# Expert stage: an image's tokens and combine rows in four buffers instead of two

**Trace summary.** The page is one execution under the profiler, slowest core; times in us unless marked ns, Lnnn a source line. Parts: engine busy times, 40 slices in busy tenths (PEclk is TensorE's granted clock), DMA queues, the critical chain, the costliest instruction groups (busy, mean ns, idle before and its releaser), DMA issues.

```text
span 1130.7 us, 21748 instructions
## 1 busy us (share of the span) xinstructions
PE 1086.5 (96%) x7803; PEld 318.6 (28%) x7804; DVE 623.4 (55%) x1765; ACT 1026.2 (91%) x1127; POOL 130.8 (12%) x137
## 2 busy tenths in 40 slices
PE   3499999999999999999999999999999999999998
PEld 3122222222222222222222222222222222233333
DVE  8423465646464737374646465554646542476865
ACT  1299999999999999999999999999999999976654
POOL 3304011111111110102010101010101101000000
PEclk9899999999999999999999999999999999999999
DMA  2523131314141414241423232232323136049895
GB/s 55 128 59 67 55 85 46 88 41 109 30 119 31 107 43 105 46 105 46 104 46 95 56 94 56 74 76 66 84 58 76 42 85 152 16 136 241 236 246 164
DMA packets 73794, 100.78 MB, mean 89 GB/s; under 512 B 17276, under 2 KB 30076, under 8 KB 73660
## 3 DMA queue, kind: packets, MB, share of 16 engines
q1 hardware_dynamic: 71404, 98.73, 34.6%
q10 hardware_dynamic: 1776, 0.24, 0.1%
q0 software_dynamic: 480, 0.06, 0.1%
HBM read 57.67 MB, written 40.37 MB: 87 GB/s over the span
## 4 chain that ended last, share of the span: by engine, by line
PE 77%; ACT 10%; issue 6%; DVE 3%; DMA 2%; SPq 0%; ACTq 0%; POOL 0%; DVEq 0%; POOLq 0%
PE psum L1653 37%; PE psum L1637 21%; ACT probs L1369 10%; PE psum L1706 4%; PE psum L1730 4%; PE psum L743 2%; DMA m_cT<-cT_d 2%; PE psum L731 1%; PE psum L747 1%; PE psum L767 1%; PE psum L772 1%; PE psum L737 1%; PE psum L753 1%; PE psum L1716 1%; DMA x_d<-x2T 0%
## 5 line engine op out<-in xcount | busy, mean ns | idle before, releaser
L1369 ACT ACTIVATE probs<-psum 128x1024 f32<-128x1024 f32 x1024 | 941.1, 1241 | 26.5 <-PE psum L1637 26.4
L1653 PE MATMUL psum<-probs,VA 128*32 128x512 f32 x4096 | 547.0, 606 | 1.9 <-ACT probs L1369 0.4
L1637 PE MATMUL psum<-QA,KA 54*128 54x512 bf16 x2048 | 331.6, 385 | 8.4 <-issue 3.6
L1637 PEld LDWEIGHTS psum<-QA,KA 54*128 54x128 bf16 x2048 | 82.0, 93 | 484.9 <-ACT probs L1369 447.1
L1441 DVE STREAM_TRANSPOSE oT<-psum 128x512 f32<-128x512 f32 x64 | 45.9, 717 | 202.3 <-PE psum L1653 201.8
L1653 PEld LDWEIGHTS psum<-probs,VA 128*32 128x32 f32 x4096 | 81.8, 108 | 151.9 <-issue 130.9
L1404 ACT ACTIVATE probs<-psum,b 128x1024 f32<-128x1024 f32 x64 | 68.1, 1111 | 41.0 <-PE psum L1706 40.9
L1706 PE MATMUL psum<-m_x,w 64*128 64x512 f32 x256 | 61.6, 596 | 2.9 <-DMA m_cT<-cT_d 2.7
L1548 DVE TENSOR_TENSOR probs<-probs,psum 128x1024 f32<-128x1024 f32 x32 | 39.1, 1220 | 33.8 <-PE psum L1716 31.1
L1730 PE MATMUL psum<-probs,w 128*64 128x512 f32 x240 | 57.3, 598 | 0.0
L1308 POOL TENSOR_TENSOR p_rstd<-p_ve,neg_half 128x8 f32<-128x8 f32 x16 | 32.9, 2055 | 207.2 <-DVE p_ve L468 207.2
(11 more groups left out here) (180 smaller groups left out, 813.6 us busy)
## 6 DMA issues: line engine op xcount, KB each, us to landing
H_all<-comb_d SPq DMA_DIRECT2D x64, 256.0 KB, 5.5
QA<-q_parts_d SPq DMA_DIRECT2D x64, 192.0 KB
KA<-k_parts_d SPq DMA_DIRECT2D x64, 192.0 KB
q_parts_d<-qk_parts SPq DMA_DIRECT2D x32, 192.0 KB, 2.5
k_parts_d<-qk_parts SPq DMA_DIRECT2D x32, 192.0 KB, 2.7
xT<-in_xT SPq DMA_DIRECT2D x16, 256.0 KB, 2.7
q_parts_d<-qk_parts SPq DMA_DIRECT2D x32, 128.0 KB, 2.6
k_parts_d<-qk_parts SPq DMA_DIRECT2D x32, 128.0 KB, 2.5
```

The source lines that it names most:

```text
L1369: nc.scalar.activation(probs[:, k % PROB_BUFS, :], score_buf(buf_of(k)), ACT.Exp).then_inc(exped, 1)
L1637: last = pe.matmul(score_buf(buf_of(k))[:, (g % 2) * BANK:(g % 2 + 1) * BANK], KA[rows_of(h, SCORE_ROWS), h // 2, jt * P:(jt + 1) * P], QA ...
L1653: last = pe.matmul(o_acc[32 * g:32 * g + 32, :], VA[:, jt, h, :], probs[:, k % PROB_BUFS, (g % 2) * BANK:(g % 2 + 1) * BANK], start=(jt == ...
```

**Old kernel.**

| | us |
|---|---|
| median of 3 runs | 1132.17 |
| lowest, highest | 1129.41, 1133.17 |
| the profiled execution's own time | 1132.75 |
| its span in the profile | 1130.7 |
| TensorE busy in it | 1086.5 (96%) |
| ScalarE busy in it | 1026.2 (91%) |
| VectorE busy in it | 623.4 (55%) |

**Reference program.**

```python
h = tok(x)                                   # patches @ W + b + pos
h = h + attention(layernorm(h))              # 8 heads over 1024 tokens, column bias from edges
t = layernorm(h)
probs = softmax(t @ router_w.T);  rw, re = top_k(probs, 2);  rw = rw / rw.sum(-1)
combine = zeros(N, 8);  combine[token, re] = rw
moe = t
for e in range(8):
    moe = moe + combine[:, e:e+1] * (gelu(t @ w1[e] + b1[e]) @ w2[e] + b2[e])
h = h + moe
```

**Patch.** The tiles of tokens (`m_x2`) and combine rows (`m_cT`) get four buffers each, with one semaphore for each buffer. The first four images are asked for ahead of the stage, in the last image of attention, instead of the first two. At the fourth unit of image b, image b + 4 is asked for instead of image b + 2; the load waits for the use of image b's buffers, as the load of image b + 2 did.

```diff
+TOKEN_BUFS = 4
-        m_x2 = sb("m_x2", [P, 2, BANK], F32)
-        m_cT = sb("m_cT", [P, 2, BANK], BF16)
+        m_x2 = sb("m_x2", [P, TOKEN_BUFS, BANK], F32)
+        m_cT = sb("m_cT", [P, TOKEN_BUFS, BANK], BF16)
-        tokens = [sem(f"m_tokens_{i}") for i in range(2)]
+        tokens = [sem(f"m_tokens_{i}") for i in range(TOKEN_BUFS)]
                 def load_tokens(b):
                     sp.wait_ge(x2_stored, 16 * (b + 1))
                     sp.wait_ge(cT_stored, 16 * (b + 1))
-                    if b >= 2:
-                        sp.wait_ge(hidden, PAIRS * (b - 1))
-                        sp.wait_ge(weights, PAIRS // 2 * (b - 1))
-                        sp.wait_ge(summed, PAIRS * (b - 2) + 1)
-                    sp.dma_start(m_x2[:, b % 2, :], x2_d[b, :, :]).then_inc(tokens[b % 2], 16)
-                    sp.dma_start(m_cT[:, b % 2, :], cT_d[b, :, :]).then_inc(tokens[b % 2], 16)
+                    if b >= TOKEN_BUFS:
+                        old = b - TOKEN_BUFS
+                        sp.wait_ge(hidden, PAIRS * (old + 1))
+                        sp.wait_ge(weights, PAIRS // 2 * (old + 1))
+                        sp.wait_ge(summed, PAIRS * old + 1)
+                    sp.dma_start(m_x2[:, b % TOKEN_BUFS, :], x2_d[b, :, :]).then_inc(tokens[b % TOKEN_BUFS], 16)
+                    sp.dma_start(m_cT[:, b % TOKEN_BUFS, :], cT_d[b, :, :]).then_inc(tokens[b % TOKEN_BUFS], 16)
                     if b == NB - 1:
-                        load_tokens(0)
-                        load_tokens(1)
+                        for n in range(TOKEN_BUFS):
+                            load_tokens(n)
                         load_residual(0)
                         load_residual(1)
-                    if u % PAIRS == 3 and u // PAIRS + 2 < NB:
-                        load_tokens(u // PAIRS + 2)
+                    if u % PAIRS == 3 and u // PAIRS + TOKEN_BUFS < NB:
+                        load_tokens(u // PAIRS + TOKEN_BUFS)
                 def hidden_rows(u):
                     b, m = u // PAIRS, u % PAIRS
                     if m == 0:
-                        pe.wait_ge(tokens[b % 2], TOKEN_LOADS * (b // 2 + 1))
+                        pe.wait_ge(tokens[b % TOKEN_BUFS], TOKEN_LOADS * (b // TOKEN_BUFS + 1))
```

More of the change, by code:

```diff
@@ L1705, in hidden_rows @@
                         rows = slice(D * t, D * (t + 1))
-                        last = pe.matmul(hid[u % 2][:, t * BANK:(t + 1) * BANK], w1[rows, m, :], m_x2[rows, b % 2, :],
+                        last = pe.matmul(hid[u % 2][:, t * BANK:(t + 1) * BANK], w1[rows, m, :], m_x2[rows, b % TOKEN_BUFS, :],
                                          start=True, stop=True)
@@ L1715, in weight_rows @@
                         rows = slice(D * t, D * (t + 1))
-                        last = pe.matmul(wgt[:, t * BANK:(t + 1) * BANK], spread[rows, m, :], m_cT[rows, b % 2, :],
+                        last = pe.matmul(wgt[:, t * BANK:(t + 1) * BANK], spread[rows, m, :], m_cT[rows, b % TOKEN_BUFS, :],
                                          start=True, stop=True)
@@ L1726, in sum_experts @@
                         for t in range(2):
-                            pe.matmul(ysum[D * t:D * (t + 1), :], b2_rows[:, t, :], m_cT[:, b % 2, :],
+                            pe.matmul(ysum[D * t:D * (t + 1), :], b2_rows[:, t, :], m_cT[:, b % TOKEN_BUFS, :],
                                       start=True, stop=False)
@@ L1746, in sum_last @@
                                 pe.matmul(last_ysum[n][D * t:D * (t + 1), cols], b2_rows[:, t, :],
-                                          m_cT[:, b % 2, cols], start=True, stop=False)
+                                          m_cT[:, b % TOKEN_BUFS, cols], start=True, stop=False)
                         for t in range(2):
```

**Estimate beforehand.** TensorE was taken to bound the expert stage. Three waits of about 1.15 us make about 3.5 us, taken as 3.3 us for the median: 1132.2 - 3.3 = 1128.9 us, range 1126.2 to 1132.2.

**Effect.** The kernel needs nearly the same time, 0.29% less.

The median of 8 runs of each kernel, taken side by side, went from 1132.16 us to 1128.70 us, 3.46 us less: a ratio of 0.9971 with a 95% interval from 0.9960 to 0.9981. The runs also draw together: before they lie between 1129.41 and 1133.94 us, after between 1127.91 and 1129.35 us. What the change removed is TensorE's waiting for late tokens and combine rows: 3.65 us of it in the profile before, none after.

A forecast was written before the change was run, and what follows sets the result against it.

The forecast's parts named there:

- TensorE limits the expert stage: Expert stage, last 140 us or so: TensorE's matmuls stand one behind the other, broken only by arriving tokens and combine rows.
- One late transfer costs about 1.15 us: First product of an image on TensorE: starts 1.27 us after the spreading matmul, not 0.22; three waits make about 3.5 us.
- The care not to add the waits: TensorE in the expert stage: matmul waits of 2.7 us and weight-load waits of 3.8 us partly overlap, so not added.
- The request is made at the same moment as before: Loads at an image's fourth unit: request unmoved, use two images later, some 16 us, so the waits should go entirely.
- The median may hold a little less waiting: Whole kernel: the measured run was a slow one of three, so 3.3 us was taken as the gain.
- The strongest way to the other side: Expert stage, DMA engines 80.4% busy: broadcast weights and stores late three times at 1.15 us, about 1133; slower by over 0.3%: 0.06.

**Why the prediction came true.**

The forecast was 1128.9 us, with 1126.2 to 1132.2 as its range; 1128.70 us was measured, 3.46 us less than before.

*TensorE limits the expert stage, and what breaks the row of its matmuls is the arrival of an image's tokens and combine rows.* Shown. In the profile before, three of the 14 loads of the stage landed after 5.2 to 6.4 us at leads of 4.0 to 5.4 us, and TensorE stood for each. Without late transfers an image takes 8.0 us of matmuls one behind the other, and with the change TensorE is busy in all of the 80 us that follow 1000 us. Asking for each load two sums of experts later, with nothing else changed, made all 14 of them late and each image 2.2 us longer, 31 us in all; the kernel took 30.8 us more than before, of which this is some 27 us, as the kernel before lost 3.65 us to late loads itself.

*One late transfer costs about 1.15 us, read from how far the first product starts behind the spreading matmul (the small one ahead of it that spreads the combine weights); three make some 3.5 us.* Confirmed: 1.05, 1.30 and 1.15 us in the chain of the kernel before, and 0.14 us for a weight load, 3.65 us in all. The care not to add the waits of matmuls (2.7 us) and of weight loads (3.8 us) was right: their sum, 6.5 us, would have been nearly twice the gain. Idle time of two queues in front of the same instruction is one wait seen twice.

*The request is made at the same moment as before, and only its use moves two images on, so the waits go entirely.* Confirmed, and this is the main cause of the result: the lead, the time from a load's issue to the moment its product is due, went from about 4.5 to about 20 us, while the landings became no quicker (median 3.1 and 3.6 us, longest 6.4 and 6.9 us), and no wait for a transfer is left on TensorE. Putting four buffers in and asking at the old time gave 1131.23 us beside 1131.27 us of the kernel before; the buffers show no gain without the earlier request. Three buffers, two images ahead, gave 1128.45 us beside the same 1131.27 us, so the fourth has shown no use.

*The median may hold a little less waiting than the profiled run, so 3.3 us rather than 3.5.* In size about right, 3.46 us in the medians, but the 0.2 us of the step are finer than the runs can tell: 26 further runs of the kernel before had a median of 1131.27 us, 0.9 us below the eight. The reason given was that the profiled run was a slow one of the three; it took 1132.75 us, 0.6 us over their median. The number of late transfers differs between two profiles with the same old request: three in the kernel before, two with four buffers. The narrower spread of the changed kernel, 1.4 us in place of 4.5, fits with that, but how many waits the unprofiled runs had was not seen.

*The strongest way to the other side was that the DMA engines, 80.4% busy, would bring the broadcast weights late to a faster TensorE, for about 1133 us.* Three such delays of 1.15 us put on the 1128.9 us make 1132.4 us, or 1135.6 us if they came on top of the time before; the 1133 us leave a part without a size. It did not come: VectorE, which uses them, waits for no transfer in the trace after the change, and their median landing is 5.5 us before and after. The busy DMA engines do matter, but on the side of the old kernel. With the broadcast loads left out after the first four, two buffers and the old request gave 1128.49 us beside 1131.27 us: the DMA share fell from 0.82 and 0.89 in two stretches of the stage to 0.38 in both, and the longest landing in it from 6.4 to 2.8 us, well inside the lead. The prediction had not asked why three of the loads landed late; the other traffic is the answer.

The Trainium skill, in "DMA: Bandwidth & Descriptors", section "Rules for kernel authors", advises to issue a DMA early and to wait on its semaphore late. The runs here agree: the same loads cost 3.65 us at a lead of about 4.5 us, nothing at 12.4 us or at 20 us, and some 31 us at 0.5 us. The same page, in "Latency and other measured facts", says that HBM's access latency rises under load, and that a lighter load of HBM makes a DMA's fixed cost smaller. The median landing of 2.6 us without the broadcast loads, beside 3.1 us with them, agrees in direction; which part of it is latency and which is sharing of the engines no run here shows.

**What to carry to other kernels.**

Compare a load's lead (issue to the start of its user) with the longest landing that the trace shows, not with the median: here a lead of about 4.5 us was beyond the median of 3.1 us and still short of 6.4 us. Look for that landing in the stage itself: without the broadcast loads the longest of the whole run was 4.3 us, on a load issued ahead of the stage, and the longest in the stage 2.8 us. Here the added buffers paid only with the request moved ahead, and one of them was enough, as 12.4 us of lead passed the longest landing of 7.2 us. Price a wait on the limiting engine by how far the start of its next instruction moves; the idle times of a matmul and of its weight load are not to be added.

**What the runs showed of the hardware.**

With two buffers and each load asked for two sums of experts later (30.8 us slower, every load late), TensorE's granted clock fell in the expert stage. In the five other profiles it is 1.00 in every stretch of 20 us from 1000 to 1120 us. Three neighbouring stretches of the run with the later loads (length, busy time of PE, PEld, DVE, ACT and POOL, granted clock, DMA share, GB/s):

```profile
1015.00:1018.00 3.00, 1.08 (x8) 0.30 (x6) 2.72 (x6) 0.60 (x1) 0.00 (x0) 0.97 0.71 208
1018.00:1021.00 3.00, 3.00 (x8) 0.97 (x8) 1.52 (x2) 1.08 (x1) 0.00 (x0) 0.50 0.90 244
1021.00:1024.00 3.00, 3.00 (x16) 0.98 (x16) 0.07 (x1) 1.15 (x2) 0.00 (x0) 0.97 1.03 238
```

and TensorE's timeline at two of the late products:

```profile
1007.61 1.99 PE L1706 MATMUL psum<-m_x,w 64*128 64x512 f32 x8 [1.95 <-DMA m_cT<-cT_d]
...
1017.79 3.66 PE L1706 MATMUL psum<-m_x,w 64*128 64x512 f32 x8 [1.92 <-DMA m_cT<-cT_d]
```

The granted clock of 0.50 is the lower level, 1.2 GHz, and the eight matmuls took 3.66 us in place of 1.99 us. Ahead of the fall TensorE had stood for 1.92 us; the 1.95 us ahead of the product at 1007.61 did not lower it, so the length of the one wait does not decide it. The clock also fell near 1033, 1108 and 1139 us, each time within 1.4 us of the start of a late product. The mean granted clock of that profiled execution is 0.978, and it took 1166.13 us where the three others of the same kernel took 1160.88 to 1162.28 us. One fall costs about 1.7 us by the matmuls above (3.66 - 1.99), so an estimate for the four is up to 6.7 us of that execution; whether the other three had such falls no profile shows. Short waits on TensorE that come back in every image can thus cost more than their own length.
